# Gated delta-rule heads: convolutions that read the projection from PSUM, with a new order of steps and a shallower pipeline of heads

## The chip, the cores and the metric

The program runs on the 8 NeuronCores of one Trainium2 chip, 4 cores to a die. Each core computes its own quarter (256 tokens) of one of the 2 sequences, and nothing is exchanged between cores. The metric is the device time in microseconds (us) of the slowest core for one execution of the whole program. The profile below is of core 4, the slowest one of the profiled execution.

## The reference, cut to what matters

The network has four sublayers, each followed by a residual sum and a layer norm: attention, a gated feed-forward layer, gated delta-rule attention, and a second feed-forward layer. The change lies in the third, which has 16 heads of width 128:

```
q = silu(causal_conv4(x @ Wq) + bias)      # depthwise, 4 taps along the tokens
k = silu(causal_conv4(x @ Wk) + bias)
v = silu(causal_conv4(x @ Wv) + bias)
alpha = sigmoid(x @ Wa + ba); beta = sigmoid(x @ Wb + bb)
for t in tokens:                           # S is a 128 x 128 state per head
    err = S @ k[t] - v[t]
    S   = alpha[t] * S - beta[t] * outer(err, k[t])
    o[t] = S @ q[t]
o = layernorm(o) * ln_w + ln_b
out = (o * sigmoid(x @ Wg)) @ Wo
```

## The kernel before, in words

**Tiling.** A core holds a window of 1024 tokens as 8 chunks of 128. Keys and values are needed for all 8 chunks, queries and outputs for the last two (`FIRST` = 6). The recurrence is done chunk by chunk. Inside a chunk the inverse of a 128 x 128 triangular matrix takes the place of 128 serial steps; it is built from 32-wide blocks on the diagonal, whose 16-wide halves GpSimd solves by elimination, and is then put together to 32, 64 and 128 rows by small matmuls.

**The steps of a head**, as `delta_heads` names them (an engine's step waits by semaphore for those of other engines):

- `proj.i.h.k` (PE, line 1553): projection i (0 keys, 1 queries, 2 values), half h (512 tokens each; queries have 260 tokens and h = 1 only), and half k of the 256-long contraction; 3 matmuls each. Half h of every projection is written to PSUM bank h, so keys, queries and values of one head and the keys of the next follow one another through the same two banks.
- `tap.i.h` (ACT): reads the bank. Line 1752 copies it to `raw_k`, `raw_q` or `raw_v` in SBUF; line 1753 writes the last of the four taps with the bias to `acc`.
- `conv.i.m` (DVE, line 1912), m = 0 to 2: adds another tap, `acc += weight * raw` shifted by m + 1 tokens, over 1023 to 1021 elements (259 to 257 for queries).
- `silu.i` (ACT, L1784): `acc` to `kq` (keys, queries), or in place (values).
- `scalars` (POOL, L1455 and L1459), `decay` (DVE, L1921, a scan that makes the decay matrix), `pair.m` (PE, L1588, key-key and query-key products; DVE, L1933, times the decay), `blocks` (ACT, L1800, the diagonal blocks), `lanes` (DVE, L1951, one transpose of 128x1024), `solve.j`, j = 0 to 4 (POOL, L1501 to L1508: 15 elimination steps of two dependent operations), `columns` (DVE, L1958), `spread` (ACT), `turned` (DVE, L1963), `y32`, `z32`, `whole` (DVE, L1969 and L1971), `y64`, `diag` (ACT, L1840 and L1843), `z64`, `y128`, `z128`: the inverse `tt`.
- `k_turn`, `v_turn`: keys and values with tokens on partitions (`ktok`, `vtok`).
- For each chunk c: `ks.c` (PE, L1672; DVE, L1976, `r_sb`), `w.c` (PE, L1685; ACT, L1862, `w_sb`), `s.c` (PE, L1693; DVE, L1983 or L1985, `state`); `pw.c` for the two output chunks. Each needs the one before it.
- `stats` (DVE, L1999; POOL, L1514 to L1520, with a power at L1516), `norm`, `o_turn`, `gate`, `og` (ACT, L1890; POOL, L1476), `out` (PE, L1725; DVE, L2012, into `x_tok`), `wo`, `round` and `split` (weights of head n + 1 into two parts; ACT, L812, and POOL, L817), `qg`.

**The order.** Engines run in order. `ORDER` has one list for each engine, written out once for a steady stage; `walk` goes through it `HUNITS + 5` = 21 times. The letter ahead of a step is the age of the head that it is for: E is the head of this stage, L the one before it, then S, O, X, Y. A step for a head outside 0 to 15 is left out, which makes the first and the last stages. So per stage one head enters and one leaves, and up to six heads are at work. An engine's stage is only a place in its list; the engines' stages don't begin together.

**PSUM.** Two banks for projections (`PROJ`), a ring of three (`ring`) for gate, pairs, turns, `pw` and `out`, one (`INV`) for the inverse, and two for the recurrence, one for even and one for odd heads (`KS`).

**DMA queue.** SP fetches, per head, alpha rows after `decay`, weights after `split`, g rows after `qg`, and the convolution's taps (`par`) after the head's ninth `conv`.

## Time and profile before

| | us |
|---|---|
| median of 3 runs (lowest, highest) | 898.24 (895.61, 907.23) |
| the profiled execution: its own time | 894.97 |
| its span on core 4 (cores: 881.6 to 893.2) | 893.2 |
| start of the delta heads on PE | 384.67 |
| last addition of the delta heads (L2012) starts | 871.57 |

| engine | busy, us | share of the span |
|---|---|---|
| PE (matmul) | 780.9 | 87% |
| DVE | 617.1 | 69% |
| ACT | 567.8 | 64% |
| POOL | 519.1 | 58% |

The delta heads take the stretch from 384 to 872 us, more than half of the span. Busy shares over the whole span mix them with the two layers ahead; what matters is the period at which heads follow one another, seen best in one operation that every head has once, such as the `lanes` transpose. Durations from the profiled execution add up to its own span; its own time is 3.3 us below the median of the three runs.

### The profile page before, as it was taken

The numbers are of one execution on the slowest core, as the hardware profiler recorded it, in microseconds if no ns is written. First come the engines' busy times: TensorE is split into PE (matmuls) and PEld (weight loads), VectorE is DVE, ScalarE is ACT, GpSimd is POOL, SyncE is SP. The second block draws the span as 40 slices with busy tenths as digits, with TensorE's granted clock in tenths as the row PEclk, the third lists the DMA queues.
The fourth block names the chain that finished last, engine by engine and source line by source line (L and its number), as shares of the span: only waits on it lengthen the run. The fifth ranks groups of instructions, "written<-read, shape, count | busy, mean of one in ns | idle before, by whom it ended". The sixth has DMA issues, their size and how long they took to land.

```text
span 893.2 us, 22442 instructions; the slowest of 8 cores (881.6 to 893.2 us)
## 1 busy us (share of the span) xinstructions
PE 780.9 (87%) x8810; PEld 549.9 (62%) x8810; DVE 617.1 (69%) x994; ACT 567.8 (64%) x1265; POOL 519.1 (58%) x978
## 2 busy tenths in 40 slices
PE   6799999999989899774889989899888988889875
PEld 3474333333322788753677777787777877778665
DVE  1668887988750466556678778878678877785435
ACT  1204777788766244344788768788678877776532
POOL 8022443334451033348888888888888888885122
PEclk9988999999975999888899989989899999996999
DMA  7420011110000000031121111112211121101200
GB/s 206 136 83 20 18 30 34 35 36 10 9 3 10 4 1 1 6 110 42 39 55 56 55 61 52 37 36 62 60 61 32 32 62 61 43 3 38 71 1 12
DMA packets 42609, 38.48 MB, mean 43 GB/s; under 512 B 9668, under 2 KB 36804, under 8 KB 42504
## 3 DMA queue, kind: packets, MB, share of 16 engines
q1 hardware_dynamic: 42504, 37.05, 14.7%
...
## 4 chain that ended last, share of the span: by engine, by line
POOL 30%; PE 11%; ACT 8%; issue 5%; DVE 3%; POOLq 0%; DVEq 0%; ACTq 0%
POOL d_term L1501 11%; POOL d_inv L1508 10%; POOL d_rs L1516 4%; POOL d_dec L1459 3%; PE ps L1553 2%; ACT d_acc_kv L1753 2%; PE ps L1672 2%; PE ps L1693 1%; PE ps L1612 1%; ACT d_raw_v L1752 1%; ACT d_ad L1800 1%; PE ps L1685 1%; POOL d_og_l L1476 1%; ACT d_w_sb L1862 1%; DVE d_lane L1951 1%
## 5 line engine op out<-in xcount | busy, mean ns | idle before, releaser
L609 ACT ACTIVATE a_prob<-ps 128x512 f32<-128x512 f32 (+2 forms) x320 | 155.1, 568 | 89.3 <-PE ps L574 87.5
L634 DVE TENSOR_REDUCE a_mx<-ps 128x2 f32<-128x1024 f32 (+3 forms) x160 | 170.4, 1113 | 39.2 <-PE ps L556 32.2
L1553 PE MATMUL ps<-x1p,d_w_parts 128*128 128x512 f32 (+2 forms) x576 | 156.1, 397 | 8.8 <-ACT d_acc_kv L1753 7.1
L511 POOL TENSOR_SCALAR_AFFINE_SELECT a_prob<-a_prob 128x128 f32<-128x128 f32 (+1 forms) x192 | 60.0, 326 | 116.0 <-ACT a_prob L609 112.4
L1501 POOL TENSOR_TENSOR d_term<-d_lane,d_inv 128x24 f32<-128x24 f32 (+5 forms) x224 | 111.1, 496 | 15.3
L1553 PEld LDWEIGHTS ps<-x1p,d_w_parts 128*128 128x128 f32 x576 | 96.4, 200 | 24.1 <-ACT d_acc_kv L1753 9.0
L1508 POOL TENSOR_TENSOR d_inv<-d_inv,d_term 128x24 f32<-128x24 f32 (+5 forms) x224 | 101.0, 451 | 17.6
L588 PE MATMUL ps<-a_prob,a_v 128*32 128x512 f32 (+3 forms) x768 | 93.0, 562 | 0.9 <-ACT a_prob L609 0.9
L574 PE MATMUL ps<-q,k 51*128 51x512 bf16 (+2 forms) x320 | 87.3, 390 | 5.1 <-DMA q<-a_nparts 3.9
L550 PE MATMUL ps<-k,q 48*128 48x512 bf16 (+3 forms) x384 | 68.3, 345 | 7.8 <-DVE a_mx L634 7.1
L1912 DVE SCALAR_TENSOR_TENSOR d_acc_kv<-d_raw_k,d_par,d_acc_kv 128x1023 f32<-128x1023 f32 (+2 forms) x48 | 63.0, 1312 | 12.3 <-ACT d_acc_kv L1753 12.1
L1693 PE MATMUL ps<-d_w_sb,d_ktok 128*128 128x128 f32 x224 | 50.2, 310 | 18.2 <-ACT d_w_sb L1862 18.0
L1912 DVE SCALAR_TENSOR_TENSOR d_acc_kv<-d_raw_v,d_par,d_acc_kv 128x1023 f32<-128x1023 f32 (+2 forms) x48 | 63.4, 1322 | 0.4 <-ACT d_acc_kv L1753 0.2
L574 PEld LDWEIGHTS ps<-q,k 51*128 51x128 bf16 x320 | 24.5, 97 | 61.0 <-ACT a_prob L609 41.4
L1685 PE MATMUL ps<-d_r_sb,d_tt 128*128 128x128 f32 x224 | 49.4, 316 | 13.3 <-DVE d_r_sb L1976 13.2
L88 PE MATMUL ps<-ident 128*128 128x128 f32 x348 | 51.7, 297 | 6.9 <-PEq L42 6.9
L1693 PEld LDWEIGHTS ps<-d_w_sb,d_ktok 128*128 128x128 f32 x224 | 37.4, 204 | 28.2 <-ACT d_w_sb L1862 23.9
L1976 DVE SCALAR_TENSOR_TENSOR d_r_sb<-ps,d_ss,d_vtok 128x128 f32<-128x128 f32 x112 | 38.2, 345 | 23.0 <-PE ps L1672 22.2
L88 PEld LDWEIGHTS ps<-ident 128*128 128x128 f32 x348 | 45.9, 207 | 9.8 <-issue 8.9
L550 PEld LDWEIGHTS ps<-k,q 48*128 48x128 bf16 x384 | 18.9, 95 | 53.3 <-DVE a_mx L634 39.1
L1985 DVE SCALAR_TENSOR_TENSOR d_state<-d_state,d_ss,ps 128x128 f32<-128x128 f32 x96 | 32.5, 340 | 25.6 <-PE ps L1693 25.2
L1753 ACT ACTIVATE d_acc_kv<-ps,d_par 128x512 f32<-128x512 f32 x64 | 49.8, 778 | 0.4
...
## 6 DMA issues: line engine op xcount, KB each, us to landing
...
q<-a_nparts SPq DMA_DIRECT2D x96, 2.0 KB
...
```

Of the source, the lines that this page charges most:

```text
L88: nc.tensor.matmul(ps[:, bank, 0:P], ident[:], ident[:], start=True, stop=True)
L550: last = nc.tensor.matmul(ps[:, bank + r, h * w:(h + 1) * w], q[p][rows, i // HT, 2 * r + h0 + h, i % HT * P:(i % HT + 1) * P], k[p][rows, ...
L574: inc(nc.tensor.matmul(ps[:, bank, 0:heads * (HALF - off)].rearrange("p (h c) -> p h c", c=HALF - off), k[p][rows, j * P:(j + 1) * P], q[p ...
L588: last = nc.tensor.matmul(ps[g * VW:(g + 1) * VW, O, off:], v1[n % 2][:, j, :], prob[:, y % PB, g, off:], start=(j == 0), stop=(y + 1 in H ...
L609: inc(nc.scalar.activation(prob[:, y % PB, g:g + heads, off:], ps[:, PLACE["st", n, x], 0:heads * w].rearrange("p (h c) -> p h c", c=w), A ...
L634: inc(nc.vector.tensor_reduce(out, ps[:, bank:bank + 2, 0:heads * w].rearrange("p r (h c) -> p r h c", c=w), AX.X, ALU.max, negate=True), ...
L1501: inc(nc.gpsimd.tensor_tensor(product[:, 0:known, :, i + 1:], below, source[:, 0:known, :, i:i + 1].to_broadcast([P, known, 2, rows]), ALU ...
L1508: inc(nc.gpsimd.tensor_tensor(rest, rest, term[:, 0:known, :, i + 1:], ALU.subtract), "solved")
L1553: last = nc.tensor.matmul(out, wp[g][:, k, i, :], xp[:, part, k, tokens], start=(k == 0 and j == 0), stop=(k == KE - 1 and j == 2))
L1693: inc(nc.tensor.matmul(ps[:, KS + n % 2, 0:P], ktok[n % 3][:, c, :], w_sb[n % 2][:], start=True, stop=True), f"s{n % 2}")
L1753: inc(nc.scalar.activation(acc[i][:, t], src, ACT.Identity, bias=par[p][:, 12 + i:13 + i], scale=par[p][:, 4 * i + 3:4 * i + 4]), "tap")
L1912: inc(nc.vector.scalar_tensor_tensor(acc[i][:, d:], src, par[p][:, 4 * i + j:4 * i + j + 1], acc[i][:, d:], ALU.mult, ALU.add), "conv")
```

## The change

Three things change in `delta_heads`:

1. The copy at line 1752 and the tensors `raw_k`, `raw_q`, `raw_v` are gone. `conv` takes its source from PSUM: for keys and values one read of 1021 to 1023 elements across both `PROJ` banks, for queries from the second bank.
2. The banks are thus in use until the third `conv` of a projection. A `proj` that overwrites a bank waits for that (`conv`), where it waited for the `tap`.
3. `ORDER` is new for all four engines. Most steps of the early part of a head move one age down: projections, `tap`, `conv`, `silu.0`, `decay`, the first two pairs (PE) and all of `solve` (POOL) are now E. `stats` on POOL and DVE and `og` and `wo` on POOL go from Y to X. Chunks 1 to 5 of the recurrence come one part of a stage earlier. `solve.4` follows `solve.3` of the same head; before, the next head's `scalars` and another's `stats` stood between them.

```diff
 ORDER = {
     "PE": """
-        L.proj.2.0.0 X.ks.4 Y.pw.7 S.v_turn.0 O.z128 X.w.4 S.v_turn.1 S.k_turn.0 O.w.0 X.s.4 L.proj.2.0.1 L.proj.2.1.0 O.s.0 X.ks.5 L.pair.0 O.ks.1
-        X.w.5 L.pair.1 L.pair.2 O.w.1 S.k_turn.1 X.s.5 O.s.1 L.proj.2.1.1 X.ks.6 O.ks.2 S.y32 Y.o_turn X.w.6 O.w.2 E.proj.0.0.0 S.z32 E.proj.0.0.1
-        O.s.2 X.pw.6 X.s.6 S.y64 E.proj.0.1.0 S.gate.0 E.proj.0.1.1 O.ks.3 X.ks.7 S.z64 O.w.3 S.gate.1 Y.out E.proj.1.1.0 O.s.3 X.w.7 E.proj.1.1.1
-        S.y128""",
+        X.ks.6 L.pair.2 E.proj.0.0.0 E.proj.0.0.1 O.ks.2 E.proj.0.1.0 X.w.6 S.y64 E.proj.0.1.1 O.w.2 X.pw.6 X.s.6 S.gate.0 O.s.2 Y.o_turn S.z64
+        X.ks.7 O.ks.3 S.gate.1 X.w.7 S.y128 S.k_turn.1 X.pw.7 O.w.3 S.z128 O.s.3 E.proj.1.1.0 E.proj.1.1.1 L.k_turn.0 S.w.0 O.ks.4 L.v_turn.0 S.s.0
+        Y.out E.proj.2.0.0 O.w.4 E.proj.2.0.1 O.s.4 L.v_turn.1 E.proj.2.1.0 S.ks.1 E.proj.2.1.1 O.ks.5 L.y32 O.w.5 S.w.1 E.pair.0 O.s.5 E.pair.1
+        S.s.1 L.z32""",
     "ACT": """
-        L.tap.0.0 O.y64 O.diag L.tap.0.1 X.w.3 O.z64 O.gate Y.w.7 Y.pw.6 S.silu.2 O.y128 Y.pw.7 L.tap.1.1 O.z128 X.w.4 S.v_turn.0 L.silu.0 O.w.0
-        S.v_turn.1 L.silu.1 L.round Y.norm X.w.5 L.tap.2.0 O.w.1 S.spread L.blocks S.y32 Y.o_turn X.w.6 O.w.2 X.round_wo L.tap.2.1 Y.og""",
+        L.round S.y32 X.w.5 O.w.1 Y.norm S.v_turn.1 L.silu.1 L.silu.2 L.blocks E.tap.0.0 X.w.6 S.y64 E.tap.0.1 O.w.2 S.diag Y.o_turn S.z64 X.pw.6
+        S.gate X.w.7 S.y128 Y.og O.w.3 S.z128 X.pw.7 E.tap.1.1 S.w.0 E.silu.0 L.v_turn.0 O.w.4 L.spread X.round_wo E.tap.2.0 E.tap.2.1""",
     "DVE": """
-        X.ks.4 L.conv.0.2 Y.pw.6 Y.pw.7 L.conv.1.0 L.conv.1.1 Y.stats L.conv.1.2 X.s.4 S.k_turn.0 O.s.0 X.ks.5 L.decay O.ks.1 L.pair.0 L.pair.1
-        S.columns L.pair.2 X.s.5 O.s.1 S.turned X.ks.6 O.ks.2 L.lanes S.k_turn.1 Y.o_turn S.whole O.s.2 L.conv.2.0 X.s.6 L.conv.2.1 O.ks.3 L.conv.2.2
-        X.ks.7 E.conv.0.0 O.s.3 E.conv.0.1 Y.out""",
+        L.pair.0 X.ks.6 L.pair.1 L.pair.2 S.whole O.ks.2 L.lanes E.conv.0.0 X.s.6 O.s.2 X.ks.7 Y.o_turn E.conv.0.1 O.ks.3 E.conv.0.2 S.k_turn.1
+        O.s.3 X.pw.6 L.k_turn.0 X.pw.7 O.ks.4 E.conv.1.0 X.stats S.s.0 L.columns E.conv.1.1 Y.out E.conv.1.2 O.s.4 L.turned E.decay O.ks.5 S.ks.1
+        E.conv.2.0 E.conv.2.1 O.s.5 E.conv.2.2 S.s.1""",
     "POOL": """
-        Y.stats S.solve.4 L.split L.qg Y.wo L.solve.0 Y.og L.solve.1 L.solve.2 L.solve.3 E.scalars""",
+        E.scalars X.stats E.split X.wo L.qg E.solve.0 E.solve.1 E.solve.2 E.solve.3 X.og E.solve.4""",
 }
...
-                before = (n, {(1, 1): (0, 1), (2, 0): (0, 0), (2, 1): (1, 1)}[i, h]) if i else (n - 1, (2, h))
-                if before[0] >= 0:
-                    W("tap", before[0], PROJECTED[before[1]])
+                of, before = (n, {(1, 1): 0, (2, 0): 0, (2, 1): 1}[i, h]) if i else (n - 1, 2)
+                if of >= 0:
+                    W("conv", of, 3 * before + 3)
...
             W("proj", n, PROJECTED[i, h])
-            if (h == 0 or i == 1) and n >= 1:
-                W("conv", n - 1, 3 * i + 3)
...
-            nc.scalar.activation(raw[i][:, t], src, ACT.Copy).then_inc(SEM["raw"][0], 1)
...
             if m == 0:
-                W("raw", n, PROJECTED[i, 1])
                 W("tap", n, PROJECTED[i, 1])
...
-            src = raw[i][:, 0:raw[i].shape[1] - d]
+            src = ps[:, PROJ + 1, 0:OT + HALO - d] if i == 1 else flat(ps[:, PROJ:PROJ + 2, :])[:, 0:T - d]
             inc(nc.vector.scalar_tensor_tensor(acc[i][:, d:], src, par[p][:, 4 * i + j:4 * i + j + 1], acc[i][:, d:], ALU.mult, ALU.add), "conv")
```

## Rows read from the trace of the kernel before

**Rows 1.** Windows: length, busy us (and count) of PE, PEld, DVE, ACT, POOL, then TensorE clock, DMA.

```profile
401.60:425.80 24.20, 11.83 (x119) 9.00 (x120) 15.55 (x17) 12.36 (x22) 20.61 (x34) 0.86 0.16 49
529.10:805.30 276.20, 253.02 (x3697) 215.33 (x3693) 220.53 (x402) 217.88 (x529) 232.87 (x399) 0.93 0.15 46
805.30:872.30 67.00, 56.20 (x753) 48.73 (x746) 30.09 (x81) 35.53 (x95) 22.18 (x55) 0.88 0.12 35
```

**Rows 2.** Page, part 4: shares of the chain that ended last, by engine.

```profile
POOL 30%; PE 11%; ACT 8%; issue 5%; DVE 3%; POOLq 0%; DVEq 0%; ACTq 0%
```

**Rows 3.** Timeline of POOL over one steady head: start us, us, what, idle before it.

```profile
695.88 0.25 POOL L1501 TENSOR_TENSOR d_first_term<-d_lane,d_unit 128x30 f32<-128x30 f32 x1 [1.16 <-DVE d_lane L1951]
...
699.27 1.22 POOL L1501 TENSOR_TENSOR d_term<-d_lane,d_inv 128x24 f32<-128x24 f32 x1
700.58 0.24 POOL L1508 TENSOR_TENSOR d_inv<-d_inv,d_term 128x24 f32<-128x24 f32 x1
...
707.50 0.27 POOL L1508 TENSOR_TENSOR d_inv<-d_inv,d_term 128x42 f32<-128x42 f32 x1
...
711.22 0.21 POOL L1455 COPY d_ss<-sc 128x32 f32<-128x32 f32 x1
711.50 1.90 POOL L1459 TENSOR_TENSOR d_dec<-ident,d_ss 128x1024 f32<-128x1024 f32 x1
...
713.63 2.67 POOL L1516 TENSOR_TENSOR d_rs<-d_ve,pow_half 128x2 f32<-128x2 f32 x1
```

**Rows 4.** Timeline of DVE over the same head.

```profile
699.03 1.37 DVE L1912 SCALAR_TENSOR_TENSOR d_acc_kv<-d_raw_v,d_par,d_acc_kv 128x1023 f32<-128x1023 f32 x1
...
707.21 0.67 DVE L2012 TENSOR_TENSOR x_tok<-x_tok,ps 128x512 f32<-128x512 f32 x1
...
713.50 2.31 DVE L1921 TENSOR_TENSOR_SCAN d_dec<-d_abc,d_dec 128x1032 f32<-128x1032 f32 x1 [0.45 <-POOL d_dec L1459]
```

**Rows 5.** Timeline of DVE, the `lanes` transposes of heads 0, 4, 5 and 15.

```profile
401.58 1.25 DVE L1951 STREAM_TRANSPOSE d_lane<-d_ad 128x1024 f32<-128x1024 f32 x1 [1.80 <-ACT d_ad L1800]
...
500.89 1.23 DVE L1951 STREAM_TRANSPOSE d_lane<-d_ad 128x1024 f32<-128x1024 f32 x1
529.10 1.24 DVE L1951 STREAM_TRANSPOSE d_lane<-d_ad 128x1024 f32<-128x1024 f32 x1
...
805.28 1.23 DVE L1951 STREAM_TRANSPOSE d_lane<-d_ad 128x1024 f32<-128x1024 f32 x1
```

**Rows 6.** Timeline of POOL in the last head, with no `conv` beside.

```profile
814.57 0.27 POOL L1501 TENSOR_TENSOR d_term<-d_lane,d_inv 128x40 f32<-128x40 f32 x1
...
819.01 0.24 POOL L1508 TENSOR_TENSOR d_inv<-d_inv,d_term 128x24 f32<-128x24 f32 x1
...
821.40 0.70 POOL L1516 TENSOR_TENSOR d_rs<-d_ve,pow_half 128x2 f32<-128x2 f32 x1
```

**Rows 7.** Groups of DVE by form: xcount, busy us, mean ns, idle before it.

```profile
L1985 DVE SCALAR_TENSOR_TENSOR d_state<-d_state,d_ss,ps 128x128 f32<-128x128 f32 x96 | 32.5, 340 | 25.6 <-PE ps L1693 25.2
...
L1912 DVE SCALAR_TENSOR_TENSOR d_acc_kv<-d_raw_k,d_par,d_acc_kv 128x1023 f32<-128x1023 f32 x16 | 21.3, 1333 | 12.1 <-ACT d_acc_kv L1753 12.1
...
L1933 DVE TENSOR_TENSOR d_ap<-ps,d_dec 128x512 f32<-128x512 f32 x32 | 21.4, 668 | 0.7 <-PE ps L1588 0.5
```

**Rows 8.** Groups of DVE by form: PSUM beside SBUF, and SBUF twice.

```profile
L688 DVE TENSOR_TENSOR x_tok<-g_tmp,x_tok 128x1024 f32<-128x1024 f32 x2 | 2.5, 1225 | 0.1
L685 DVE TENSOR_TENSOR x_tok<-ps,x_tok 128x1024 f32<-128x1024 f32 x2 | 2.4, 1224 | 6.7 <-PE ps L919 6.7
```

**Rows 9.** Groups of ACT by form, 500 to 780 us.

```profile
L1843 ACT ACTIVATE d_tt<-d_ttp 32x256 f32<-32x256 f32 x40 | 16.6, 415 | 1.0
L1800 ACT ACTIVATE d_ad<-d_ap 32x256 f32<-32x256 f32 x40 | 16.4, 410 | 0.7
L1752 ACT ACTIVATE d_raw_v<-ps 128x512 f32<-128x512 f32 x21 | 12.4, 590 | 0.0
```

**Rows 10.** Timeline of DVE, the first head's first `conv` steps.

```profile
389.08 4.71 DVE L1912 SCALAR_TENSOR_TENSOR d_acc_kv<-d_raw_k,d_par,d_acc_kv 128x1023 f32<-128x1023 f32 x3 [4.31 <-ACT d_acc_kv L1753]
```

**Rows 11.** Timelines of DVE and PE, the last head: `columns`, `w.0`, the last addition.

```profile
824.57 0.30 DVE L1958 STREAM_TRANSPOSE d_cols<-d_inv 128x128 f32<-128x128 f32 x1
...
841.98 0.46 PE L1685 MATMUL ps<-d_vtok,d_tt 128*128 128x128 f32 x2 [0.51 <-issue]
...
871.57 0.69 DVE L2012 TENSOR_TENSOR x_tok<-x_tok,ps 128x512 f32<-128x512 f32 x1 [2.38 <-PE ps L1725]
```

**Rows 12.** Timeline of PE in a dense stretch: two `proj` steps.

```profile
696.01 0.94 PE L1553 MATMUL ps<-x1p,d_w_parts 128*128 128x512 f32 x3
...
697.54 0.96 PE L1553 MATMUL ps<-x1p,d_w_parts 128*128 128x512 f32 x3
698.34 0.38 PE L1693 MATMUL ps<-d_w_sb,d_ktok 128*128 128x128 f32 x2
```

More of the change, by code:

```diff
@@ L1306, in delta_heads @@
     acc = [acc_kv[:, 0], acc_q[:], acc_kv[:, 1]]
-    raw_k, raw_q, raw_v = sb("raw_k", [P, T]), sb("raw_q", [P, OT + HALO]), sb("raw_v", [P, T])
-    raw = [raw_k, raw_q, raw_v]
     gb = sb("gb", [P, OC, P])
@@ L1350, in delta_heads @@
             ("o_turned", 1, 2), ("outp", 1, 2),
-            ("raw", 5, 0), ("tap", 5, 0), ("graw", 1, 0), ("silu", 3, 0), ("v_tok", 2, 0), ("ad", 4, 0), ("spread", 2, 0), ("yh", 1, 0), ("ym", 1, 0), ("diag", 6, 0), ("off64", 3, 0), ("y2_out", 2, 0),
+            ("tap", 5, 0), ("graw", 1, 0), ("silu", 3, 0), ("v_tok", 2, 0), ("ad", 4, 0), ("spread", 2, 0), ("yh", 1, 0), ("ym", 1, 0), ("diag", 6, 0), ("off64", 3, 0), ("y2_out", 2, 0),
             ("off128", 2, 0), *both("w_out", 8), ("o", OC, 0), ("normed", 1, 1), ("affine", 1, 0),
```

## The prediction

> **What bounds the kernel now.** I read the busy table first, then the busy time of each engine in windows, then the chain that ended last, and last the engines' timelines side by side over one head. The `lanes` transpose, one per head, gives the period: from head 5 to head 15 it moves from 529.10 to 805.28 us, ten intervals of 27.6 us each [rows 5]. In that stretch PE is busy for 92% of the time, POOL for 84%, DVE for 80% and ACT for 79% [rows 1]. Busiest is not what bounds: 30% of the whole span's chain lies on POOL, 11% on PE [rows 2]. POOL's list explains it. Its operations are small and mostly each wait for the one before, so between any two lie some 0.08 us that count as idle; its only real waits per steady head are about 1.2 us for `lanes` [rows 3] and some tenths for `og`. So POOL sets the period.
>
> The lesson is in POOL's durations. An elimination operation takes 0.24 to 0.28 us, but six per head take 1.1 to 1.25 us, and each of these overlaps one of the six long `conv` operations of DVE: the one at 699.27 (1.22 us) runs beside the `conv` at 699.03 (1.37 us) [rows 3, 4]. Beside DVE's `out` addition, at 707.21, which reads one operand from PSUM and one from SBUF, POOL's operation at 707.50 takes 0.27 us [rows 3, 4]. The `conv` reads two SBUF tensors. The scan does too, and POOL's power takes 2.67 us beside it [rows 3, 4] against 0.70 us without it [rows 6]. So here a DVE operation with two SBUF inputs holds up POOL's, and one with a PSUM input doesn't. The Trainium skill says the same ("SBUF — State Buffer", section "SBUF: two separate sides": VectorE and GpSimd share a port pair, exclusively, when a VectorE operation has two SBUF inputs); by that rule, the trace agrees.
>
> What it costs: from the start of `solve` at 695.88 to its twelfth step's end at 711.22 are 15.3 us [rows 3], 14.1 us without `og` and its wait. Undisturbed, the two first operations take 0.9 us and each later one 0.334 us (14 of them from 814.57 to 819.25 [rows 6]): 0.9 + 22 x 0.334 = 8.2 us. So 5.9 us per head are lost to `conv`.
>
> **Part 1, the copy goes.** ACT loses four operations of 0.59 us and one of 0.38 us per head [rows 9], overlapped by 0.1 us each: 2.3 us of 21.8 busy us. ACT is not the bound, so in the steady state this is worth something only where a `tap` is waited for. In the first head it brings `conv` forward by 0.5 us.
>
> **Part 2, `conv` reads PSUM.** The nearest rows for its own duration are two additions of 128x1024, 1.224 us with a PSUM source and 1.225 us with two SBUF sources [rows 8]: nothing lost. The shift with a scale may cost a little more, so I take 1.25 us from start to start, bounded by 1.22 us and by the 1.33 us of today [rows 7, 8]; over the five long or short ones on the loop below this is at most 0.4 us per head either way. The Trainium skill speaks against the edit here: "VectorE: DVE Perf Modes", section "Rules for kernel authors", advises to copy PSUM to SBUF first where many operations follow, and its section "The TRN2 errata" gives a PSUM source 62 cycles (65 ns) more per operation. By that rule five `conv` on the loop below would cost 0.3 us per head and the total would be an estimated 879 us. The pair of additions shows no such difference [rows 8].
> For POOL the gain is the 5.9 us: without it, POOL's work per head is 27.6 - 5.9 - 1.2 = about 20.5 us, so POOL's throughput stops being the bound.
>
> **Part 3, banks held and the new order.** What is late next? With `solve` whole and all of it between `lanes` and `columns` in DVE's list, there is a loop through DVE's own order, from one head's `lanes` to the next head's. I add it up from start to start with undisturbed durations:
> - `lanes` and hand-over 1.35 us [rows 5]; `solve` 0.9 + 28 x 0.334 = 10.25 us; `og` 0.75 us before `solve.4`: `columns` starts at 12.4.
> - `columns` 0.25, `conv.1.1` and `conv.1.2` 0.8, `out` 0.6, `s.4` 0.27, `turned` 0.44: 2.4 us. POOL's `scalars` (0.21 + 1.90 [rows 3]) fit beside them.
> - the scan 2.3 us [rows 4].
> - `ks.5`, `ks.1`, `s.5`, `s.1` at 0.27 (busy 0.34 [rows 7], overlapped), three `conv.2` at 1.25: 4.8 us.
> - three `pair` and `ks.6`: 0.6 + 0.27 + 0.6 + 0.4 = 1.9 us [rows 7].
> - `blocks` on ACT, four at 0.41 [rows 9], with hand-overs: 1.9 us, which also covers `whole` and `ks.2`.
>
> Sum 25.7 us. Between `lanes` and `columns` DVE has only some 10 us of work, but it must wait for others there. Following all four lists through one period with PE at 0.80 us per `proj` step [rows 12] and 0.22 us per small product, I find: `conv.0.0` waits 0.9 us, as `proj.0.0` may start only after `conv.2.2` of the head before (the new wait), and four steps and two taps follow; `o_turn` waits some 0.5 to 1 us behind ACT's `diag` (six of 0.41 [rows 9]); `k_turn.0` 0.1 to 0.6 us for PE. DVE reaches `columns` at 12.3, just as `solve` ends. Nothing is left over, so each tenth by which PE or ACT is late goes into the period. Queued behind the new wait on PE are `ks.2`, `w.6`, `y64` and `w.2`, of which DVE waits for the first right after `pair.2`, inside the 1.9 us of `blocks`. POOL waits 4 us per head, which hides `stats` (its power still beside the scan), `split`, `wo` and `qg`. SP's fetches keep their order and have most of a period each; moving them costs nothing, and would cost a landing of some 4 us if a release came a whole period later. I add 0.5 us for PE's slower stretches and for waits that I can't see: period 26.2 us, with 25.4 us (the loop, everything on time) as the floor.
>
> **Ramp.** `lanes` of head 0 starts at 401.58 now [rows 5]. In the new list the values' `conv.2` come before the pairs. `conv` of the keys starts at 388.5 instead of 389.08 [rows 10], ends at 392.3; queries wait for PE and a tap, 395.3; scan to 397.6; values 398.0 to 401.8; pairs to 403.5; `blocks`; `lanes` at 405.4: 3.8 us later. The first four intervals take 99.3 us now (401.58 to 500.89 [rows 5]; the first of them 24.2 us, PE busy for only half of it [rows 1]); the loop gives 23.3 us with no recurrence beside it, then 23.9, 24.7 and 25.0: 96.9 us. The next eleven take 304.4 us now, and 11 x 26.2 = 288.2 then. `lanes` of head 15: 405.4 + 96.9 + 288.2 = 790.5 instead of 805.28, 14.8 us earlier.
>
> **Tail.** From there to the end of the last addition are 67.0 us [rows 1]: 19.3 to `columns`, 17.4 to `w.0`, 30.3 to the end [rows 5, 11]. The first becomes 12.4 (no `conv` beside it, no `stats` of another head before `solve.4`). The second is a chain of products and ACT copies, which I add up to 14.8 us in the new lists, `diag` in front of `z64` included. The third, eight chunks in a row and the output, stays. 57.5 us, 9.5 us less.
>
> **Sum.** 14.8 + 9.5 = 24.3 us off the profiled execution's 894.97, so 870.7. The median is 3.3 us above that execution, so 898.2 - 24.3 = 874 us. The layers on either side are untouched.
>
> **The rivals.**
> - *The new loop is no shorter than the old period.* For it: zero slack at `columns`, PE busy in 92% of the stretch [rows 1], and the same banks' ring of `proj`, `tap`, `conv`, each now waiting for the next. Against it: PE's wanted work is some 22 to 23.5 us per head, and the walk closes at 25.7. Lateness of 1 to 2 us per head (period 27 to 28) costs 15 to 25 us of the gain: 885 to 898 us, within 2%.
> - *`conv` from PSUM holds up POOL all the same* (slower). It still reads `acc` from SBUF and writes it there. Then `conv.0` and `conv.1.0` lie inside `solve`, on the loop: 3 x 0.93 + 0.15 = 2.9 us per head more, over 15 intervals 44 us: 918 us. It decides against the kernel by 2% from some 2.8 us per head. Against it stand the `out` addition above and the pairs, which read PSUM and SBUF while POOL stays at 0.2 us.
> - *The banks' hold decides* (slower, far less likely): were PE 3 us later at `proj.0.0` than in the sum, `conv.0` would push `columns` out to a period of 29.2 us: 874 + 15 x 3.0 = 919 us.
> - *The edit doesn't do what it says*, POOL being held by something else beside `conv`, such as its writes. The same as the second.
> - *Better than the sum*: the floor of 25.4 us and a shorter tail give 861 us.
>
> **How the numbers follow.** The forecast with its neighbours down to the floor has 0.60, the long loop 0.28, the held POOL 0.08, the banks 0.04. The range goes from the better end, 859, to most of the way into the first rival, 894. A measurement of this kernel can tell about 2% from no change, 880.3 and 916.2 us here. Faster by over 2%: 0.60; within it 0.28; slower 0.12.
>
> **What the profile would show.** Right: no elimination operation of POOL over 0.5 us beside a `conv`; `conv` of 1023 elements at 1.22 to 1.34 us; `lanes` at a period of 25.4 to 26.8; POOL waiting about 4 us for `lanes`, DVE hardly for `columns`; `lanes` of head 0 later by 3 to 5 us; the tail under 60 us. Wrong: DVE waiting for ACT's taps at `conv.0.0` by more than 2 us (the first rival or the third), or POOL's long operations still there (the second).

## The result: 905.7 us, 0.8% slower, and the profile after

The changed kernel takes 905.65 us in the median of 6 runs (903.97 to 921.25), the kernel before 898.75 (895.36 to 907.23, 6 runs). The ratio is 1.0076, 95% interval 1.0047 to 1.0105: slower by 0.5 to 1.1%, well inside the 2% that I called no change. The forecast was 874 us with a range of 859 to 894. The time is outside it, and on the other side. Ratios here and below leave out runs in which one die ran longer at a lower clock (here those of 920.18 and 921.25 us), while medians and ranges are over all runs. The profiled execution took 903.97 us, with a span of 902.2 us on its slowest core, core 7.

First what came as forecast. The page of the changed kernel, part 4 (shares of the chain that ended last) and part 5 (groups: busy us, mean ns, idle before it):

```profile
PE 16%; DVE 12%; issue 9%; POOL 9%; ACT 7%; DMA 3%; SPq 0%; POOLq 0%; DVEq 0%; ACTq 0%
...
L1906 DVE SCALAR_TENSOR_TENSOR d_acc_kv<-ps,d_par,d_acc_kv 128x1023 f32<-128x1023 f32 (+2 forms) x96 | 122.6, 1277 | 32.9 <-ACT d_acc_kv L1748 32.0
...
L1506 POOL TENSOR_TENSOR d_inv<-d_inv,d_term 128x24 f32<-128x24 f32 (+5 forms) x224 | 57.8, 258 | 17.6
L1499 POOL TENSOR_TENSOR d_term<-d_lane,d_inv 128x24 f32<-128x24 f32 (+5 forms) x224 | 57.3, 256 | 16.6
```

POOL fell from 30% of the chain [rows 2] to 9%. Its elimination operations have a mean of 0.26 us; none is held beside a `conv` any more, where 1.22 us stood before [rows 3]. `conv` takes 1.28 us. Nothing is left of the hold, and the kernel is slower all the same. The windows of core 7, for the first interval between two `lanes`, for heads 5 to 15, and for the tail, answer to [rows 1]; under them the `lanes` of heads 0, 4, 5 and 15, `columns` of the last head and the last addition, which answer to [rows 5, 11].

```profile
407.20:430.30 23.10, 16.36 (x217) 13.12 (x216) 15.97 (x20) 10.40 (x18) 12.87 (x34) 0.72 0.06 5
541.70:818.50 276.80, 247.95 (x3689) 219.01 (x3682) 213.78 (x401) 201.43 (x482) 161.39 (x399) 0.93 0.17 49
818.50:881.40 62.90, 51.30 (x608) 43.03 (x608) 24.90 (x74) 33.53 (x91) 19.99 (x56) 0.95 0.13 37
```

```profile
407.18 1.25 DVE L1945 STREAM_TRANSPOSE d_lane<-d_ad 128x1024 f32<-128x1024 f32 x1 [1.80 <-ACT d_ad L1795]
...
513.73 1.25 DVE L1945 STREAM_TRANSPOSE d_lane<-d_ad 128x1024 f32<-128x1024 f32 x1 [0.90 <-ACT d_ad L1795]
542.25 1.25 DVE L1945 STREAM_TRANSPOSE d_lane<-d_ad 128x1024 f32<-128x1024 f32 x1 [0.90 <-ACT d_ad L1795]
...
818.49 1.25 DVE L1945 STREAM_TRANSPOSE d_lane<-d_ad 128x1024 f32<-128x1024 f32 x1 [0.89 <-ACT d_ad L1795]
...
830.57 0.31 DVE L1952 STREAM_TRANSPOSE d_cols<-d_inv 128x128 f32<-128x128 f32 x1 [1.65 <-POOL d_inv L1506]
...
880.74 0.69 DVE L2006 TENSOR_TENSOR x_tok<-x_tok,ps 128x512 f32<-128x512 f32 x1 [2.38 <-PE ps L1723]
```

POOL is busy for 161 of 277 us instead of 233 of 276, and the period is still 27.7 us. Set beside the sum, in us, on the slowest core of each profile (core 4 before, core 7 after; the stage starts with DVE's first operation of it, at 384.50 and at 383.09):

| stretch | before | forecast | after | of it missed |
|---|---|---|---|---|
| start to `lanes` of head 0 | 17.1 | 20.9 | 24.1 | 3.2 |
| four intervals | 99.3 | 96.9 | 106.6 | 9.7 |
| eleven intervals | 304.4 | 288.2 | 304.8 | 16.6 |
| tail to the last addition | 67.0 | 57.5 | 62.9 | 5.4 |
| sum | 487.8 | 463.5 | 498.4 | 34.9 |

In the four intervals core 7 is not typical: cores 0 and 2 to 5 take 99.2 to 99.7 us for them, core 7 106.6, with 6.5 us of waits for a transfer (below) and a granted clock of 0.72, 0.70 and 0.75 in the first three, where cores 0, 4 and 5 have 0.93, 0.86 and 0.87.

Where the time went can be seen only head by head. On core 2 four intervals between `lanes` in a row last 29.9, 26.9, 28.5 and 25.6 us. The work is the same in each (369 or 370 products, 40 or 41 operations of DVE). The windows of the four, with the granted clock third from the end:

```profile
667.10:697.10 30.00, 27.93 (x370) 24.95 (x369) 21.67 (x41) 20.26 (x50) 15.75 (x40) 0.83 0.13 41
697.10:724.00 26.90, 24.83 (x370) 21.89 (x369) 21.30 (x41) 20.11 (x49) 15.74 (x40) 0.94 0.18 58
724.00:752.40 28.40, 26.36 (x369) 23.45 (x368) 21.42 (x40) 20.05 (x48) 15.74 (x40) 0.88 0.14 41
752.40:778.00 25.60, 23.39 (x370) 20.58 (x369) 21.32 (x41) 20.15 (x50) 17.43 (x40) 1.00 0.22 68
```

The window at full clock is 25.6 us long, inside my 25.4 to 26.8. With a mean clock of 0.94, 0.88 and 0.83 the others are longer by 1.3, 2.8 and 4.4 us. Windows of the first of them, and the same spot in the last:

```profile
672.00:673.00 1.00, 0.07 (x1) 0.00 (x0) 0.72 (x2) 0.95 (x3) 0.84 (x3) 1.00 0.00 0
...
673.00:674.00 1.00, 0.51 (x10) 0.51 (x12) 1.00 (x2) 0.95 (x5) 0.77 (x4) 0.64 0.00 0
674.00:683.00 9.00, 9.00 (x61) 8.54 (x58) 4.34 (x11) 4.86 (x13) 6.57 (x19) 0.50 0.00 1
...
758.00:759.00 1.00, 0.04 (x2) 0.04 (x2) 1.00 (x2) 0.93 (x4) 0.83 (x3) 1.00 0.00 0
759.00:769.00 10.00, 10.00 (x98) 9.08 (x99) 8.63 (x20) 7.52 (x20) 8.67 (x22) 1.00 0.01 2
```

PE stands idle around 672, its clock drops to 1.2 GHz (0.50), and it then works without a break for 9 us at half speed. The same pause at 758 has no such consequence. Most of the loss lies between `lanes` and `columns` (timeline of core 2, first the slow interval, then the fast one):

```profile
667.14 1.25 DVE L1945 STREAM_TRANSPOSE d_lane<-d_ad 128x1024 f32<-128x1024 f32 x1 [0.89 <-ACT d_ad L1795]
...
683.24 0.30 DVE L1952 STREAM_TRANSPOSE d_cols<-d_inv 128x128 f32<-128x128 f32 x1
...
752.45 1.25 DVE L1945 STREAM_TRANSPOSE d_lane<-d_ad 128x1024 f32<-128x1024 f32 x1 [0.89 <-ACT d_ad L1795]
...
764.90 0.30 DVE L1952 STREAM_TRANSPOSE d_cols<-d_inv 128x128 f32<-128x128 f32 x1
```

That is 16.1 us against 12.45, and the sum had 12.4. DVE does not wait at `columns`: it comes there late, because the steps that it does before wait for PE, 2.36 us for one `s` and 1.60 us for `k_turn` in the slow interval, 0.52 and 0.60 us in the fast one. What PE waits for in its pause, and what ACT does meanwhile (timelines of core 2):

```profile
671.60 0.47 PE L1683 MATMUL ps<-d_r_sb,d_tt 128*128 128x128 f32 x2
673.49 1.12 PE L1651 MATMUL ps<-d_ty,d_ap 64*64 64x64 f32 x16 [1.42 <-ACT d_tt L1846]
```

```profile
669.92 1.73 ACT L1838 ACTIVATE d_tt<-d_ttp 32x256 f32<-32x256 f32 x4
671.68 0.57 ACT L1879 ACTIVATE d_o_g<-ps,d_ln 128x256 f32<-128x256 f32 x1
672.27 0.38 ACT L1844 ACTIVATE d_ty<-ps 32x256 f32<-32x256 f32 x1
672.67 0.77 ACT L1846 ACTIVATE d_tt<-ps 32x256 f32<-32x256 f32 x2
```

PE's `y128` waits for ACT's `z64` copies, and these stand in ACT's list behind the whole of `diag`, whose four last copies take 1.73 us. In the old lists they did too, but PE had more to do between: the products of `y128` waited for these copies 0.4 us in all 16 heads of core 4. The new lists bring the two together. The pause is 1.42 us long in nearly every head of core 2 (14 waits, 21.0 us).

Before, the clock fell as well. On core 4, three windows with PE less busy, then the fall:

```profile
717.00:718.00 1.00, 0.39 (x5) 0.15 (x3) 0.00 (x0) 1.00 (x4) 0.75 (x4) 1.00 0.83 250
718.00:719.00 1.00, 0.46 (x2) 0.26 (x2) 0.39 (x2) 1.00 (x3) 0.86 (x3) 1.00 1.05 313
719.00:720.00 1.00, 0.71 (x3) 0.71 (x4) 0.82 (x3) 1.00 (x5) 1.00 (x1) 0.76 0.39 108
720.00:723.00 3.00, 3.00 (x72) 2.45 (x72) 1.92 (x5) 1.33 (x4) 2.26 (x3) 0.51 0.31 74
```

There it lasted some 3 us, in other heads of this core up to 7, and the mean clock of the steady stretch was 0.93 before as after. The falls seem to cost time before, too. Two steady intervals, one of core 4 and one of core 0:

```profile
694.56:722.33 27.77, 25.43 (x384) 21.62 (x380) 22.07 (x41) 21.86 (x53) 23.55 (x41) 0.93 0.17 49
...
747.48:773.59 26.11, 24.00 (x382) 20.36 (x370) 22.13 (x41) 21.84 (x53) 23.19 (x41) 1.00 0.18 53
```

Of the intervals of heads 5 to 14 on all cores of the kernel before, the two at full clock (cores 0 and 6) last 26.1 us, those at 0.95 and 0.96 last 26.9 to 27.4, and those at 0.91 to 0.94 last 27.4 to 28.3. By these rows (no run tested it) the old period of 27.6 us was POOL's only in part: at full clock it was 26.1, where the new order's is 25.4.

A second new wait is for a transfer: ACT's first `tap` of a head waits for the convolution's parameters, 15.8 us in all on core 7 (6.5 of it in the first four intervals) and 23.1 on core 1, but 0.9 to 3.7 us on cores 0, 2 and 5. SP fetches them behind its wait for `qg`, which comes a stage later than before.

### The profile page after: what moved, and what is told of

Same layout as the page of the kernel before. It is cut to its first block, busy times and chain, and to the rows that moved or that the text cites. A ratio compares the mean times of both kernels' runs of the same rounds, so it can differ in the third digit from the quotient of the medians.

```text
span 902.2 us, 22299 instructions; the slowest of 8 cores (889.3 to 902.2 us)
## 1 busy us (share of the span) xinstructions
PE 781.8 (87%) x8810; PEld 571.1 (63%) x8810; DVE 606.6 (67%) x994; ACT 539.3 (60%) x1185; POOL 405.7 (45%) x978
## 3 DMA queue, kind: packets, MB, share of 16 engines
HBM read 33.30 MB, written 2.36 MB: 40 GB/s over the span
## 4 chain that ended last, share of the span: by engine, by line
PE 16%; DVE 12%; issue 9%; POOL 9%; ACT 7%; DMA 3%; SPq 0%; POOLq 0%; DVEq 0%; ACTq 0%
DVE d_acc_kv L1906 4%; PE ps L1551 4%; DMA d_par<-in_dpar 3%; POOL d_inv L1506 3%; POOL d_term L1499 3%; DVE d_dec L1915 2%; PE ps L1691 2%; DVE d_ap L1927 2%; PE ps L1594 2%; PE ps L1683 1%; ACT d_ad L1795 1%; ACT d_tt L1838 1%; ACT d_acc_kv L1748 1%; PE ps L1651 1%; PE ps L1670 1%
## 5 line engine op out<-in xcount | busy, mean ns | idle before, releaser
L1551 PE MATMUL ps<-x1p,d_w_parts 128*128 128x512 f32 (+2 forms) x576 | 161.2, 408 | 14.7 <-DVE d_acc_kv L1906 12.4
L1906 DVE SCALAR_TENSOR_TENSOR d_acc_kv<-ps,d_par,d_acc_kv 128x1023 f32<-128x1023 f32 (+2 forms) x96 | 122.6, 1277 | 32.9 <-ACT d_acc_kv L1748 32.0
L1551 PEld LDWEIGHTS ps<-x1p,d_w_parts 128*128 128x128 f32 x576 | 102.3, 214 | 30.0 <-DVE d_acc_kv L1906 11.2
L574 PE MATMUL ps<-q,k 51*128 51x512 bf16 (+2 forms) x320 | 83.1, 372 | 10.2 <-DMA q<-a_nparts 7.7
L588 PE MATMUL ps<-a_prob,a_v 128*32 128x512 f32 (+3 forms) x768 | 85.7, 521 | 0.6 <-POOL a_prob L511 0.4
L817 POOL TENSOR_TENSOR d_w_parts<-d_wr,d_w_parts 128x1024 fp32r<-128x1024 f32 x16 | 37.9, 2366 | 67.3 <-ACT d_w_parts L812 67.3
L1506 POOL TENSOR_TENSOR d_inv<-d_inv,d_term 128x24 f32<-128x24 f32 (+5 forms) x224 | 57.8, 258 | 17.6
L1499 POOL TENSOR_TENSOR d_term<-d_lane,d_inv 128x24 f32<-128x24 f32 (+5 forms) x224 | 57.3, 256 | 16.6
L574 PEld LDWEIGHTS ps<-q,k 51*128 51x128 bf16 x320 | 23.3, 94 | 62.8 <-ACT a_prob L609 42.4
L1857 ACT ACTIVATE d_w_sb<-ps 128x128 f32<-128x128 f32 x128 | 34.4, 280 | 40.3 <-PE ps L1683 39.6
L1670 PE MATMUL ps<-d_state,d_kq 128*128 128x128 f32 x224 | 46.8, 305 | 2.3 <-DVE d_state L1979 1.6
```

The source lines that it names most:

```text
L574: inc(nc.tensor.matmul(ps[:, bank, 0:heads * (HALF - off)].rearrange("p (h c) -> p h c", c=HALF - off), k[p][rows, j * P:(j + 1) * P], q[p ...
L588: last = nc.tensor.matmul(ps[g * VW:(g + 1) * VW, O, off:], v1[n % 2][:, j, :], prob[:, y % PB, g, off:], start=(j == 0), stop=(y + 1 in H ...
L1499: inc(nc.gpsimd.tensor_tensor(product[:, 0:known, :, i + 1:], below, source[:, 0:known, :, i:i + 1].to_broadcast([P, known, 2, rows]), ALU ...
L1506: inc(nc.gpsimd.tensor_tensor(rest, rest, term[:, 0:known, :, i + 1:], ALU.subtract), "solved")
L1551: last = nc.tensor.matmul(out, wp[g][:, k, i, :], xp[:, part, k, tokens], start=(k == 0 and j == 0), stop=(k == KE - 1 and j == 2))
L1906: inc(nc.vector.scalar_tensor_tensor(acc[i][:, d:], src, par[p][:, 4 * i + j:4 * i + j + 1], acc[i][:, d:], ALU.mult, ALU.add), "conv")
```

## The experiments

Each ran beside the kernel before (896.4 to 896.9 us in the median), and ratios are against it. Theory: the clock's falls eat the gain. First rival: the parameters that land late.

**e1_par**, the early parameters:

```diff
-            W("qg", n, 1)
-            fetch_g(n + 1)
             if n + 2 < HUNITS:
                 W("conv", n, 9)
                 fetch_par(n + 2)
+            W("qg", n, 1)
+            fetch_g(n + 1)
```

> The changed kernel with one edit on SP's queue: the taps' weights (par) of head n + 2 are fetched as soon as head n's ninth conv is done, ahead of the wait for qg, which the new order moved a whole stage later. Theory 1 (late fetch): the waits of ACT's first tap for this DMA, 0.9 to 22 us per core in the changed kernel and 16 and 22 us on its worst cores 7 and 1, go to zero; those cores gain most of that, the least hit cores nothing; slowest core 890 to 899 us; the mean interval between lanes of the later heads stays at 27.3 to 27.8 us on the cores that hardly waited. Rival (the wait only hid another that ends as late, such as the bank's hold): the waits go but the time stays at 902 to 908 us.

Measured: 904.49 us (900.54 to 911.59, 8 runs), ratio 1.0086 (1.0045 to 1.0127). The wait is gone from every core, and the time stands, as the rival had it. Core 7's first four intervals do fall from 106.6 to 99.4 us, but the eleven after them stay at 305.8, and the slowest core of this profile, core 5, takes 314.7 for them. Intervals keep lengths of 25.4, 26.9, 28.5 and 29.9 us. The late transfer was real, and without it the falls of the clock leave the time where it was.

**e2_diag**, e1_par with `diag` split: its two copies for `y128` stay, the four for later products go behind the `z64` copies.

```diff
-O.w.2 S.diag Y.o_turn S.z64 X.pw.6
-        S.gate X.w.7 S.y128 ...
+O.w.2 S.diag.0 Y.o_turn S.z64 X.pw.6
+        S.gate X.w.7 S.diag.1 S.y128 ...
```

> As e1_par, and ACT's diag is split: the two copies into tn stay where they were, the four into tt (1.7 us) go behind w.7, so that z64's copies and with them PE's y128 come 1.7 us earlier. Theory 2 (a hole of 1.4 to 2 us in PE ahead of y128 is followed by a fall of TensorE's clock to 1.2 GHz, and that half speed lies on the loop): the hole gets under 0.5 us or moves, fewer intervals have a low clock, the mean interval falls to 26 to 26.7 us, 8 to 20 us below e1_par. Rival (the clock falls for another reason, or the hole only moves to z128): mean clock as in e1_par, time within 4 us of it.

Measured: 871.19 us (867.71 to 873.48, 4 runs), ratio 0.9716 (0.9674 to 0.9759). That is 33 us below e1_par, more than the 8 to 20 expected. Two windows of core 2, 100 us each:

```profile
560.00:660.00 100.00, 93.12 (x1472) 82.01 (x1471) 84.93 (x161) 79.14 (x192) 67.69 (x160) 1.00 0.19 55
660.00:760.00 100.00, 93.15 (x1472) 82.02 (x1471) 84.92 (x161) 78.94 (x193) 68.73 (x161) 1.00 0.17 50
```

The clock is full throughout both windows, and all intervals of heads 5 to 15 are 25.0 or 25.1 us on every core. PE's wait for the `z64` copies, 21.4 us over 15 heads on core 2 of e1_par, is 1.5 us.

**e3_fill**, e1_par with the list untouched, and six products that nobody reads in an unused part of `gate`'s bank, ahead of the pause:

```diff
             if k == KE - 1:
+                for _ in range(6):
+                    last = nc.tensor.matmul(ps[:, BANK[n, "gate"], OT:OT + P], ident[:], ident[:], start=True, stop=True)
                 inc(last, "gproj")
```

> As e1_par, and PE does six more 128x128 products with the identity behind gate.1, into an unused part of the gate's bank, in the hole ahead of y128 (1.3 us at 2.4 GHz, results unused). Theory 2 (the hole brings the clock down): the clock stays at 2.4 GHz in nearly all intervals, lanes intervals gather at 25.5 to 26 us, time 20 to 30 us below e1_par, 865 to 878 us. Rival (the clock falls whatever PE does there, or lateness of PE is what makes the period): the added work makes each interval up to 1.3 us longer or leaves it, time 0 to 15 us above e1_par.

Measured: 875.86 us (871.49 to 879.25, 4 runs), ratio 0.9769 (0.9713 to 0.9825). Core 2 over four intervals, and two `lanes` 25.39 us apart:

```profile
660.00:761.00 101.00, 97.72 (x1517) 86.76 (x1517) 84.90 (x160) 79.93 (x192) 68.67 (x159) 1.00 0.18 49
```

```profile
675.82 1.25 DVE L1947 STREAM_TRANSPOSE d_lane<-d_ad 128x1024 f32<-128x1024 f32 x1 [0.89 <-ACT d_ad L1797]
701.21 1.25 DVE L1947 STREAM_TRANSPOSE d_lane<-d_ad 128x1024 f32<-128x1024 f32 x1 [0.89 <-ACT d_ad L1797]
```

More work on the busiest engine made the kernel 29 us faster than e1_par, as the theory had it. This is the run that tells clock from order: no step is moved, and only `gate`'s signal to ACT comes after the six products. The loop with `diag` unsplit is 25.4 us at full clock, here and in the intervals of e1_par whose clock was full; the split takes it to 25.05. So of e2_diag's 33 us some 5 (15 x 0.33) are a shorter loop, and the rest is the clock.

**e5_diag_alone**, the split without the early parameters:

> The changed kernel with nothing but ACT's four `diag` copies of the third product (1.7 us together) moved from ahead of `z64` to behind `w.7`, still ahead of `y128`; the parameter fetch stays behind the wait for `qg`. Theory (the clock falls on the loop because PE stands idle about 1 us ahead of `y128`; the late parameter fetch costs little): the whole gain of the earlier run with both edits, 868 to 876 us, steady interval 25.0 to 25.4 us at full clock. Rival (once the clock is out of the way, the parameters landing late are what comes next): 878 to 890 us, with some 5 to 20 us of waits of ACT and DVE for the parameters on the slowest cores.

Measured: 878.07 us (874.98 to 893.67, 4 runs; 877.02 without the longest), ratio 0.9774 (0.9693 to 0.9855). That is between the two expectations, or at the lower edge of the rival's. The waits for parameters are 0.4 to 7.3 us by core; on core 5 (7.3 us) one interval is 28.3 us after a wait of 1.8 us, at a mean clock of 0.94. So the late transfer costs about nothing in the total while the clock falls in most heads, and some 6 us once it doesn't: these 4 runs begin at 874.98, those of e2_diag end at 873.48.

**e4_copy**, e1_par with ACT's copies restored and `conv` reading them, in the new order and with the banks held as in the changed kernel:

```diff
+            nc.scalar.activation(raw[i][:, t], src, ACT.Copy).then_inc(SEM["raw"][0], 1)
             inc(nc.scalar.activation(acc[i][:, t], src, ACT.Identity,
...
-            src = ps[:, PROJ + 1, 0:OT + HALO - d] if i == 1 else flat(ps[:, PROJ:PROJ + 2, :])[:, 0:T - d]
+            src = raw[i][:, 0:raw[i].shape[1] - d]
```

> As e1_par, but ACT copies the projection to SBUF again and conv reads that copy; order, bank waits and all else as in the changed kernel. Theory 3 (a conv with two SBUF inputs holds up POOL; from PSUM it doesn't): POOL's elimination operations beside conv are back at 1.1 to 1.25 us, solve with og takes 14 to 15 us instead of 11.3, the loop is longer by 2.5 to 3 us at a full clock and ACT has 2.3 us more: 25 to 45 us above e1_par. Rival (the loop is bound elsewhere, so that a longer solve is hidden): under 10 us above e1_par.

Measured: 975.63 us (974.46 to 987.62, 5 runs), ratio 1.0892 (1.0842 to 1.0941): 71 us over e1_par, far above the expectation. Its clock is 0.93 in the steady stretch, so three causes are mixed: copies, held operations, clock. The next three runs start from e2_diag, where the clock is full, and take them apart.

**e6_copy_idle**: e2_diag, ACT makes the copies, and `conv` still reads PSUM.

> The 871 us kernel (early parameters, split `diag`) with ACT making the five copies of the projection into SBUF again (4 x 0.59 and 0.38 us per head), which nobody reads: `conv` still reads PSUM. This prices the removed work of ACT alone. Theory (ACT is not the bound; a copy ahead of each `tap` delays it by 0.5 us, only the tap of `conv.0.0` lies on DVE's path, with slack of a few tenths): steady interval up by 0 to 0.8 us, total 871 to 885 us. Rival (ACT's 2.3 us go into the loop whole, or open PE's hole again so that the clock falls): interval up 1.5 to 3 us, 895 to 920 us.

Measured: 892.16 us (888.12 to 897.72, 10 runs), ratio 0.9951 (0.9916 to 0.9986). Every steady interval is 26.4 us at a clock of 1.00. So the copies alone cost 1.4 us per head, 21 us in all: between theory and rival, closer to the rival. The first `conv` of a head waits 1.85 us for its tap, where it waited 0.67 in e2_diag. ACT isn't the bound by its busy share (108.5 of 130 us), but part of what is put ahead of its taps goes into the loop.

**e7_copy_read**: the same with `conv` reading the copies.

> As the run with idle copies, and now `conv` reads the SBUF copy, in the new order, with `diag` split. POOL's elimination is held by eight or nine `conv`, 0.93 us each. Theory (the price of the held POOL lies on the loop at full clock: 3 x 0.93 + 0.15 = 2.9 us per head as in my second rival, up to 5 us if `stats` and `split` are pushed too): 45 to 75 us over the run with idle copies, interval 28 to 30 us. Rival (most of the 71 us measured with unsplit `diag` was the clock): 20 to 40 us over it. POOL's elimination operations with means of 0.45 us or more either way.

Measured: 982.61 us (981.15 to 985.61, 4 runs), ratio 1.0955 (1.0880 to 1.1029). That is 90 us over e6_copy_idle, again above the expectation; intervals mostly of 32 to 33 us, 5.8 us longer in the mean, with a granted clock of 0.95 over 560 to 690 us of core 1. The clock has little part in it: the two steady intervals with full clock (cores 4 and 7) are 32.2 us long. Part of it was expected, POOL held by `conv`: on core 1 some three elimination operations per head take over 0.5 us, and a head's 28 take 2.9 us more in all (their means are 0.35 and 0.37 us, where I expected 0.45 or more). The rest is the reverse. Timelines of core 1, first DVE's, then POOL's:

```profile
703.78 1.28 DVE L1915 SCALAR_TENSOR_TENSOR d_acc_kv<-d_raw_k,d_par,d_acc_kv 128x1023 f32<-128x1023 f32 x1 [1.85 <-ACT d_acc_kv L1754]
...
716.31 2.14 DVE L1915 SCALAR_TENSOR_TENSOR d_acc_q<-d_raw_q,d_par,d_acc_q 128x258 f32<-128x258 f32 x1
...
722.78 4.58 DVE L1915 SCALAR_TENSOR_TENSOR d_acc_kv<-d_raw_v,d_par,d_acc_kv 128x1023 f32<-128x1023 f32 x2
```

```profile
703.83 1.33 POOL L1508 TENSOR_TENSOR d_inv<-d_inv,d_term 128x26 f32<-128x26 f32 x1
...
716.27 1.90 POOL L1459 TENSOR_TENSOR d_dec<-ident,d_ss 128x1024 f32<-128x1024 f32 x1
...
723.70 2.58 POOL L817 TENSOR_TENSOR d_w_parts<-d_wr,d_w_parts 128x1024 fp32r<-128x1024 f32 x1 [3.88 <-ACT d_w_parts L812]
726.24 1.71 POOL L1470 TENSOR_TENSOR d_wo_l<-d_wo,d_wo_h 128x256 fp32r<-128x256 f32 x1
```

At 703.8 `conv` began first and POOL's 0.25 us operation took 1.33. At 716.3 POOL began first, by 0.04 us, and the queries' `conv` of 0.44 us ended at 718.45, 0.28 us after POOL's 1.90 us were over. At 722.8 two values' `conv` needed 4.58 us instead of 2.6, around POOL's 2.58. The groups of both runs by form:

```profile
L1915 DVE SCALAR_TENSOR_TENSOR d_acc_kv<-d_raw_v,d_par,d_acc_kv 128x1022 f32<-128x1022 f32 x6 | 19.5, 3258 | 0.2
...
L1915 DVE SCALAR_TENSOR_TENSOR d_acc_kv<-d_raw_k,d_par,d_acc_kv 128x1023 f32<-128x1023 f32 x5 | 6.4, 1283 | 10.0 <-ACT d_acc_kv L1754 10.0
```

```profile
L1915 DVE SCALAR_TENSOR_TENSOR d_acc_kv<-ps,d_par,d_acc_kv 128x1023 f32<-128x1023 f32 x14 | 18.0, 1283 | 13.2 <-ACT d_acc_kv L1754 13.0
L1915 DVE SCALAR_TENSOR_TENSOR d_acc_kv<-ps,d_par,d_acc_kv 128x1022 f32<-128x1022 f32 x14 | 17.9, 1279 | 0.2
```

The second values' `conv` takes 3.26 us from SBUF (first fence) and 1.28 from PSUM (second). The Trainium skill ("SBUF — State Buffer", section "SBUF: two separate sides") calls the port pair an exclusive lock, for which whichever starts first keeps the other out for its whole instruction; these rows agree, in both directions. Undisturbed the two sources cost the same, 1.283 us, so the dearer PSUM source that the prediction weighed at 0.3 us per head isn't seen.

Over a head of core 1 the second values' `conv` takes 1.9 us more in the mean and the middle one of the queries 1.6. With POOL's 2.9 that is 6.4 us for the 5.8 measured; an estimate, as some of it must be hidden.

**e9_query** narrows the reverse hold down: e2_diag with only the queries' three `conv` reading a copy, for which ACT makes one more operation of 0.39 us.

> The 871 us kernel with only the queries' three `conv` (257 to 259 columns) reading an SBUF copy, which ACT makes (one operation of 0.38 us per head more); the keys' and values' six still read PSUM, so only the first query `conv` (0.48 us) can touch the elimination. In the run with all nine from the copy the middle one, beside POOL's `scalars` product of 1.90 us, took 2.14 us instead of 0.44. Theory (the hold goes both ways, a long SBUF-only operation of POOL stops DVE's as well, and this one lies on DVE's loop): steady interval up by 1.7 us plus 0 to 0.4 us for the copy, 26.7 to 27.2 us; total 896 to 906. Rival (only POOL is held, the 2.14 us had another cause): interval up by at most 0.8 us, total 871 to 884.

Measured: 897.07 us (892.35 to 907.96, 10 runs), ratio 1.0018 (0.9975 to 1.0061), in the theory's range. The middle query `conv`, beside `scalars` in every head (groups by form, core 1):

```profile
L1916 DVE SCALAR_TENSOR_TENSOR d_acc_q<-d_raw_q,d_par,d_acc_q 128x258 f32<-128x258 f32 x7 | 15.0, 2143 | 0.0
...
L1458 POOL TENSOR_TENSOR d_dec<-ident,d_ss 128x1024 f32<-128x1024 f32 x7 | 13.3, 1898 | 0.6
```

The intervals go from 25.05 to 26.6 us on core 1 (26.6 or 26.9 on the others), 26 us in all. This one operation of 258 columns is 1.7 us longer per head than from PSUM (2.14 against 0.45), the first of the queries' by under 0.1 and the third not at all. So it accounts for nearly all of it; what ACT's copy adds wasn't measured by itself.

**e8_tail**: e2_diag with `ALONE = 0` instead of 4, which puts the idle products of the last head's last four chunks behind its first four too.

> The 871 us kernel with the idle 128x128 identity products, which the last head's chunks 4 to 7 have after each step, put after the steps of its chunks 0 to 3 too. In the 871 us kernel PE's clock is 0.50 in much of the first 20 us in which the last head's chunks run alone. Theory (PE idles there between short products and falls to the lower level; each product at 1.2 GHz is 0.2 us longer on a chain of three per chunk): 1 to 4 us less, 867 to 870. Rival (each idle product delays the next real one by 0.2 to 0.4 us on the same chain and PE is low anyway): 0 to 4 us more. The steady interval is unchanged at 25.05 us.

Measured: 870.53 us (869.12 to 905.07, 4 runs), ratio 0.9696 (0.9619 to 0.9773). Against e2_diag 0.7 us less in the median, which these runs can't tell from nothing: inconclusive.

**e10_block**: e8_tail, and POOL makes the last of the four `blocks` copies in its idle time.

```diff
-            for q in range(NQ):
+            for q in range(NQ - 1):
                 r = slice(q * QB, (q + 1) * QB)
                 inc(nc.scalar.activation(ad[n % 2][r], ap[n % 4][r, 0:TB, r], ACT.Copy), "ad")
...
+            r = slice(3 * QB, 4 * QB)
+            inc(nc.gpsimd.tensor_copy(ad[n % 2][r], ap[n % 4][r, 0:TB, r]), "ad")
```

> The kernel with idle products after the last head's first chunks (870.5 us), and the fourth of ACT's four `blocks` copies (32x256, SBUF to SBUF, 0.41 us each in a row, between the last `pair` and `lanes`) given to POOL, which stands idle there for 4.9 us per head. Theory (the loop runs from `lanes` over `solve`, `columns` and DVE's list through `blocks` back to `lanes`; ACT's part shrinks by 0.4 us if POOL's copy takes under 1.1 us from the last `pair`): interval 24.6 to 24.8 us, total 863 to 867. Rivals: POOL's copy of 32 partitions takes over 1.5 us and is what `lanes` waits for, interval 25.1 to 25.6, total 871 to 879; or PE, busy 23.3 of 25.0 us, is next and gives no more than 0.1 us per head, total 868 to 871.

Measured: 862.76 us (861.20 to 868.18, 4 runs), ratio 0.9615 (0.9526 to 0.9704), every steady interval 24.6 us, in the theory's range, and the total just under it. POOL's copy and ACT's three (timelines of core 1):

```profile
668.83 0.40 POOL L1494 COPY d_ad<-d_ap 32x256 f32<-32x256 f32 x1 [1.88 <-issue]
```

```profile
668.74 1.29 ACT L1810 ACTIVATE d_ad<-d_ap 32x256 f32<-32x256 f32 x3 [0.98 <-DVE d_ap L1944]
```

0.4 us taken out of `blocks` is 0.4 us of the period. That shows the loop: it runs through `blocks`. This is the fastest version, some 42 us below the changed kernel.

## Why the prediction was wrong, point by point

- **What bounds the kernel before: "So POOL sets the period" holds in part.** With POOL's held operations gone, POOL's share of the chain fell from 30% to 9%, and the elimination took its undisturbed time. `lanes` to `columns` in the last head takes 12.1 us (12.4 forecast). The hold was right in kind. But the two old intervals at full clock are 26.1 us long. By them some 1.5 of the 27.6 us came with the falls of the clock, an estimate that no run tested, and removing POOL's hold could not give those back.
- **The loop as the next bound: right in its size.** I summed 25.7. Unsplit and at full clock it is 25.4 (e3_fill); e10_block shows `blocks` on it. That 25.4 is also the floor that I named is luck, as I had not worked the floor out. The first four intervals come to 96.9 us on the slowest core of e2_diag (96.4 to 98.2 over the cores), the forecast to the tenth (96.9). That is partly luck too: their clock was not full, and `diag` was split. The first takes 23.1 in the changed kernel (23.3 forecast). `conv.0.0` waits 0.67 us in most heads (0.9 forecast) and POOL 4.9 us for `lanes` (4 forecast).
- **The step that failed: "I add 0.5 us for PE's slower stretches and for waits that I can't see: period 26.2 us".** The term measured 2.3 us on core 7 (27.7 less 25.4) and up to 3.2 on core 5 of e1_par. The clock of 0.93 in the steady stretch was in my rows [rows 1], and it is 0.93 again in the changed kernel. I walked the lists with PE at the durations of a dense stretch, and put 0.5 us for everything that the falls do, though by the intervals above they cost even the old kernel some 1.5 us per head. With PE's work on the loop ("each tenth by which PE or ACT is late goes into the period", as I wrote), a fall of 10 us costs 4.4 us. I also had the pause in hand: `diag` in front of `z64` stands in the sum, priced at 0.5 to 1 us for `o_turn` and at nothing for PE. The cost of such a pause is not its own 1.4 us. It is the half clock behind it. With the clock full and the parameters early, but the order as forecast (e3_fill), the total is 875.86 us beside the forecast's 874.
- **Ramp, forecast +3.8 us, measured +7.0 on core 7, +4.3 on core 1.** The values' second tap ended 1.1 us after the scan on core 7, and the first values' `conv` waited 1.2 us for it; I had it as ready. There the first `conv` also began 1.7 us later than summed. The clock was 0.61 from 384 to 395 us, which fits but wasn't tested. The four intervals after it lost 9.7 us against the sum on core 7. Early parameters took 7 us of that away (e1_par: 99.4 us), though the clock there was higher too, 0.93 instead of 0.72 in the first. On core 2 they lost 2.3.
- **Tail, forecast 57.5, measured 62.9.** `columns` to `w.0` takes 17.3 us instead of 14.8 and the rest 33.6 instead of 30.3. The clock doesn't explain the rest: it is 1.00 over it both before and after. What does wasn't tested; in the 871 us version the tail is no shorter (63 to 70 us over the cores).
- **The new wait on `conv.2.2`, the banks' hold: no fault of theirs.** At full clock the period closes where the walk had it.
- **SP's fetches "keep their order and have most of a period each; moving them costs nothing, and would cost a landing": the condition came true.** The release does come a stage later. The price is up to 7 us in the first four intervals of core 7, 0 to 1 us of the total in this kernel (e1_par), and about 6 us at full clock (e5_diag_alone).
- **The rivals.** The first gave the period, 27 to 28 us, though by another cause (it had the rings of banks in mind) and with tail and ramp better than they are; that is why its 885 to 898 us still lies short. By its own sum, 15 intervals 0.8 to 1.8 us longer, it should have said 886 to 901. The second, that `conv` from PSUM holds up POOL, is refuted by the changed kernel itself. Its price of 2.9 us per head was for one direction; e7_copy_read gives 5.8.
- **Part 1, the copies' 2.3 us of ACT: "worth something only where a `tap` is waited for".** It is waited for in every head: the copies cost 1.4 us (e6_copy_idle).

So the change holds two good parts, worth 21 us (copies) and 90 us (source) on the new order with a full clock. It has one bad place in that order, worth 33 us, 28 or 29 of them by the clock. Without it, and with the parameters early, the kernel is 2.8% faster than before instead of 0.8% slower (e2_diag).

What stays open: why one pause of PE is followed by a fall and the same one 86 us later isn't. Which pauses brought the old kernel's falls wasn't looked for, and whether idle products would help it as they helped the new one wasn't tried. By 26.1 us instead of 27.6 it could gain some 22 us over 15 heads, an estimate from two intervals. Whether the source alone pays in the old order wasn't tried, as the old lists would wait in a circle with the banks held for `conv`.
